# First norm's scaling moved from VectorE to GpSimd, and the router's steps made for two batches at once

### What does this kernel compute?

```python
x = _layernorm(x + attention(x))        # 16 heads, rope, causal softmax
x = _layernorm(x + cross(x, ctx_1024))  # two crossed attentions, mixed by a sigmoid gate
x = _layernorm(x + ffn(x))              # 16 experts; each takes its 512 best tokens

# in the ffn:
rms = sqrt(mean(xf * xf) + EPS)
xn = xf / rms * norm_weight
logits = xn @ router_weight.T + router_bias
probs = softmax(logits)                 # over the 16 experts
_, idx = top_k(logits.T, top_k)
```

### What does the change do?

GpSimd makes the scaling of x1 itself, for each batch right behind the power that makes its root, with a small operation (`hold_pool`) between. The step for the first batch (root and scaling) moves on GpSimd from ahead of the rope of batch 0 to behind it; on VectorE the moments of the first batch move from slot 0 to slot 1. The router's addition, maximum, reciprocal and two products, made once for each batch before, are made once for a pair; their products are now tensor by tensor, with the reciprocal broadcast, and the semaphores count pairs where they counted batches.

```diff
...
@@ -271,9 +271,9 @@
 
             dve.memset(dve_pad[:], 0.0)
 
-        def hold_pool(pool):
-
-            pool.tensor_tensor(pool_pad[:], eps_col[0:1, :], eps_col[0:1, :], ALU.add)
+        def hold_pool(pool, place=0):
+
+            pool.tensor_tensor(pool_pad[:, place:place + 1], eps_col[0:1, :], eps_col[0:1, :], ALU.add)
 
         block = ctx.enter_context(nc.Block())
 
...
@@ -501,7 +501,12 @@
                 need(pool, var1_ready, n + 1)
                 pool.tensor_tensor(rstd1[:, j], mv1[:, j, 1:2], eps_col[:], ALU.add).then_inc(pool1, 1)
                 need(pool, pool1, n + 1)
-                pool.tensor_tensor(rstd1[:, j], rstd1[:, j], minus_half[:], ALU.pow).then_inc(rstd1_ready, 1)
+                pool.tensor_tensor(rstd1[:, j], rstd1[:, j], minus_half[:], ALU.pow).then_inc(rstd1_made, 1)
+                need(pool, kept, g)
+                need(pool, x1T_done, g)
+                need(pool, rstd1_made, n + 1)
+                hold_pool(pool, 1 + j)
+                pool.tensor_scalar(x1[:, j], pre1[:, j], mv1[:, j, 0:1], rstd1[:, j], ALU.subtract, ALU.mult).then_inc(x1_ready, 1)
 
             def norm2_roots(g):
 
...
@@ -537,9 +542,9 @@
                     pool.wait_ge(first_loaded, 16 * len(FIRST_LOADS))
                 if isinstance(i, int) and i == 0:
                     pool.wait_ge(later_loaded, 16 * len(LATER_LOADS))
-                norm1_root(i - 1, 0)
                 rope_products_of(i + 1, 0)
                 rope_sums(i + 1, 0)
+                norm1_root(i - 1, 0)
                 split_x(i + 1, 1)
                 split_context(i - 1)
                 gate_ends(i - 2, 0)
...
@@ -598,7 +603,7 @@
                 if j == 0:
 
                     need(pe, v_ready, G * g)
-                    need(pe, lg_step, G * (g - 3))
+                    need(pe, lg_step, g - 3)
                 else:
                     need(pe, v_ready, G * g + 1)
                     need(pe, x1T_copied, g - 1)
...
@@ -850,7 +855,7 @@
                 if not exists(g):
                     return
 
-                need(pe, lg_step, G * (g + 1))
+                need(pe, lg_step, g + 1)
                 if exists(g + 4):
                     need(pe, qkb_ready, G * (g + 5))
                 else:
...
@@ -1062,8 +1067,8 @@
                 if not exists(g):
                     return
                 n = G * g + j
-                need(act, row_ready, n - 1)
-                need(act, lmax_ready, n + 1)
+                need(act, row_ready, g)
+                need(act, lmax_ready, g + 1)
                 act.activation(lexp[:, j], lg[:, j], ACT.Exp, bias=lmax[:, j], accum_out=lsum[:, j]).then_inc(lexp_ready, 1)
 
             def logitsT_out(g):
...
@@ -1203,20 +1208,10 @@
                 dve.tensor_tensor(pre1[:, j], bank[3 + j][:, 0:D], xb[:, j], ALU.add).then_inc(pre1_ready, 1)
                 need(dve, pre1_ready, n + 1)
                 dve.bn_stats(stats[:, 0], pre1[:, j]).then_inc(stats1, 1)
-                need(dve, rstd1_ready, n - 1)
+                need(dve, x1_ready, n - 1)
                 need(dve, stats1, n + 1)
                 hold_dve(dve)
                 dve.bn_aggr(mv1[:, j], stats[:, 0]).then_inc(var1_ready, 1)
-
-            def norm1(g, j):
-                if not exists(g):
-                    return
-                n = G * g + j
-
-                need(dve, kept, g)
-                need(dve, x1T_done, g)
-                need(dve, rstd1_ready, n + 1)
-                dve.tensor_scalar(x1[:, j], pre1[:, j], mv1[:, j, 0:1], rstd1[:, j], ALU.subtract, ALU.mult).then_inc(x1_ready, 1)
 
             def x1T_low(g):
                 if not exists(g):
...
@@ -1319,26 +1314,27 @@
                 need(dve, rrms_ready, g + 1)
                 dve.scalar_tensor_tensor(row[:, j, 0:D], x2[:, j], rrms2[:, j], nw[:], ALU.mult, ALU.mult).then_inc(xn_ready, 1)
 
-            def router_maximum(g, j):
-                if not exists(g):
-                    return
-                n = G * g + j
-                need(dve, lexp_ready, n - 1)
+            def router_maximum(g):
+                if not exists(g):
+                    return
+                both = [P, G, E]
+                need(dve, lexp_ready, G * g)
                 need(dve, lgT_done, g)
                 need(dve, lg_done, G * (g + 1))
-                dve.tensor_tensor(lg[:, j], bank[5][:, D + j * E:D + (j + 1) * E], br[:], ALU.add).then_inc(lg_step, 1)
-                need(dve, lg_step, n + 1)
-                dve.tensor_reduce(out=lmax[:, j], in_=lg[:, j], axis=AX_X, op=ALU.max, negate=True).then_inc(lmax_ready, 1)
-
-            def router_probs(g, j):
-                if not exists(g):
-                    return
-                n = G * g + j
-                need(dve, lexp_ready, n + 1)
-                dve.reciprocal(lrec[:, j], lsum[:, j]).then_inc(lrec_ready, 1)
-                need(dve, lrec_ready, n + 1)
-                dve.tensor_scalar(row[:, j, D:ROW], lexp[:, j], lrec[:, j], None, ALU.mult)
-                dve.tensor_scalar(probs[:, bass.ts(n, 1), :].rearrange("p o e -> p (o e)"), lexp[:, j], lrec[:, j], None, ALU.mult).then_inc(row_ready, 1)
+                dve.tensor_tensor(lg[:], bank[5][:, D:D + G * E].rearrange("p (j e) -> p j e", j=G), br[:].unsqueeze(1).to_broadcast(both),
+                                  ALU.add).then_inc(lg_step, 1)
+                need(dve, lg_step, g + 1)
+                dve.tensor_reduce(out=lmax[:], in_=lg[:], axis=AX_X, op=ALU.max, negate=True).then_inc(lmax_ready, 1)
+
+            def router_probs(g):
+                if not exists(g):
+                    return
+                both = [P, G, E]
+                need(dve, lexp_ready, G * (g + 1))
+                dve.reciprocal(lrec[:], lsum[:]).then_inc(lrec_ready, 1)
+                need(dve, lrec_ready, g + 1)
+                dve.tensor_tensor(row[:, :, D:ROW], lexp[:], lrec[:].to_broadcast(both), ALU.mult)
+                dve.tensor_tensor(probs[:, bass.ts(g, G), :], lexp[:], lrec[:].to_broadcast(both), ALU.mult).then_inc(row_ready, 1)
 
             def body(i):
                 for s in range(G * UNITS):
...
@@ -1347,8 +1343,7 @@
                         values_out(i - 2, 0, 0)
                     if s == 2:
                         v_out(i, 1)
-                        for j in range(G):
-                            router_maximum(i - 3, j)
+                        router_maximum(i - 3)
                     if s == 3:
                         qkT_low(i + 1, 0)
                     if s == 4:
...
@@ -1361,12 +1356,11 @@
                     maxima(*unit(i, s + 2))
                     if s == 0:
                         values_out(i - 2, 1, 0)
-                        norm1_stats(i - 1, 0)
                         cross_maxima(i - 2, 0)
                     if s == 1:
                         normalise_heads(i - 1, 1)
                         cross_maxima(i - 2, 1)
-                        norm1(i - 1, 0)
+                        norm1_stats(i - 1, 0)
                     if s == 2:
                         cross_reciprocal(i - 2, 0)
                         heads_low(i - 1, 1)
...
@@ -1374,10 +1368,8 @@
                         norm1_stats(i - 1, 1)
                         cross_reciprocal(i - 2, 1)
                     if s == 4:
-                        for j in range(G):
-                            router_probs(i - 3, j)
+                        router_probs(i - 3)
                         v_out(i + 1, 0)
-                        norm1(i - 1, 1)
                         gate_out(i - 2, 0)
                     if s == 5:
                         normalise_heads(i, 0)
```

More of the change, by code:

```diff
@@ L108, in decoder_attention @@
         eps_col = sb("eps_col", [P, 1])
-        pool_pad = sb("pool_pad", [1, 1])
+        pool_pad = sb("pool_pad", [1, 1 + G])
         dve_pad = sb("dve_pad", [1, 1])
@@ L214, in decoder_attention @@
         pool1 = sem("pool1")
-        rstd1_ready = sem("rstd1_ready")
+        rstd1_made = sem("rstd1_made")
         x1_ready = sem("x1_ready")
@@ L394, in body @@
                         n = G * (i - 3) + j
-                        need(sp, row_ready, n + 1)
+                        need(sp, row_ready, i - 2)
                         sp.dma_start(rows_dram[:, bass.ts(n, 1), :], row[:, j:j + 1, :]).then_inc(row_stored[j], 16)
```

### What does the profiler show before the change?

One profiled execution on the slowest core, in us unless ns is written; L12 is line 12 of the kernel. 1 busy time (PEld: TensorE's weight loads), 2 busy tenths in 40 slices (PEclk: granted clock), 3 DMA queues, 4 the chain that ended last, 5 costly groups with the idle time before them and its releaser, 6 DMA issues. The chain is left out here.

```text
span 1839.6 us, 41854 instructions
## 1 busy us (share of the span) xinstructions
PE 1539.8 (84%) x12466; PEld 1375.9 (75%) x12466; DVE 1443.0 (78%) x3491; ACT 955.1 (52%) x2607; POOL 1072.2 (58%) x1467
## 2 busy tenths in 40 slices
PE   5899999999999999999999999411559999989950
PEld 4788888888888888888988888300448888778840
DVE  4688888888888888888888887588848777877735
ACT  3566666666656666666666665200334334433417
POOL 4556666666666666656656753100078888888733
PEclk9999999999999999999999999755779999999975
DMA  5424334334333333433333441100045545454428
GB/s 183 129 85 130 118 98 129 113 103 122 115 108 116 117 112 110 120 115 106 115 123 106 115 116 37 49 0 0 4 141 132 137 117 137 112 136 112 109 46 343
DMA packets 152994, 203.22 MB, mean 110 GB/s; under 512 B 27937, under 2 KB 130209, under 8 KB 147185
## 3 DMA queue, kind: packets, MB, share of 16 engines
q1 hardware_dynamic: 136880, 176.88, 30.9%
q0 software_dynamic: 14336, 17.35, 5.5%
q10 hardware_dynamic: 1728, 8.39, 1.1%
HBM read 134.28 MB, written 68.26 MB: 110 GB/s over the span
## 5 line engine op out<-in xcount | busy, mean ns | idle before, releaser
L935 ACT ACTIVATE probs_a<-bank,nmax 128x128 f32<-128x128 f32 x1024 | 297.8, 400 | 14.6 <-DVE nmax L1165 12.1
L1916 PE MATMUL cbank<-xeT,w 128*128 128x512 f32 x768 | 196.0, 413 | 33.1 <-ACT h_full L1970 27.7
L1970 ACT ACTIVATE h_full<-cbank,b 128x512 f32<-128x512 f32 x128 | 88.0, 688 | 239.3 <-PE cbank L1916 180.8
L1916 PEld LDWEIGHTS cbank<-xeT,w 128*128 128x128 f32 x768 | 149.8, 198 | 74.3 <-ACT h_full L1970 33.5
L1933 PE MATMUL cbank<-w,h 128*128 128x256 f32 x1536 | 185.1, 280 | 0.6 <-DVE h L2014 0.6
L1933 PEld LDWEIGHTS cbank<-w,h 128*128 128x128 f32 x1536 | 181.9, 188 | 1.8 <-DVE h L2014 1.0
L1165 DVE TENSOR_REDUCE nmax<-bank 128x4 f32<-128x512 f32 x256 | 174.6, 682 | 8.2 <-PE bank L624 5.7
L639 PE MATMUL bank<-ident,probs_a 128*128 128x128 f32 x1024 | 155.0, 274 | 0.8 <-ACT probs_T L945 0.7
L624 PE MATMUL bank<-kstack,qstack 128*128 128x256 f32 x512 | 151.5, 377 | 0.0
L639 PEld LDWEIGHTS bank<-ident,probs_a 128*128 128x128 f32 x1024 | 123.4, 142 | 13.7 <-ACT probs_T L945 1.2
L2012 DVE CAST h<-h_full 128x512 fp32r<-128x512 f32 x128 | 92.5, 722 | 39.9 <-ACT h_full L1970 39.3
(11 more groups left out here) (267 smaller groups left out, 4507.3 us busy)
## 6 DMA issues: line engine op xcount, KB each, us to landing
qk_halves<-qkT SPq DMA_DIRECT2D x64, 512.0 KB, 2.8
w_raw<-in_w SPq DMA_DIRECT2D x32, 1024.0 KB, 4.9
qstack<-qk_halves SPq DMA_DIRECT2D x192, 128.0 KB, 2.9
kstack<-qk_halves SPq DMA_DIRECT2D x384, 64.0 KB, 2.9
normed_rows<-row SPq DMA_DIRECT2D x64, 136.0 KB, 1.9
xT_raw<-in_xT SPq DMA_DIRECT2D x64, 128.0 KB, 2.5
xb<-in_x SPq DMA_DIRECT2D x32, 256.0 KB, 2.8
cT_raw<-in_cT SPq DMA_DIRECT2D x32, 256.0 KB, 3.2
```

The source lines that it names most:

```text
L935: last = act.activation(probs_a[:, t, h], bank[t % 2][:, h * T:(h + 1) * T], ACT.Exp, bias=nmax[:, UNITS * j + t, h:h + 1])
L1916: last = pe.matmul(bank[m % 2][:], w1[:, k, a, c, m * P:(m + 1) * P], xeT[:, b, c, :], start=(s == 0 and c == 0), stop=(s == 2 and c == DC ...
L1970: act.activation(h_full[:, m % 2], bank[m % 2][:], ACT.Gelu, bias=b1[:, k, m:m + 1]).then_inc(gelu_ready, 1)
```

### What were the times without the change?

| what | value |
| --- | --- |
| median of 3 runs | 1837.71 us |
| profiled execution | 1841.6 us, span 1839.6 us |
| mean granted TensorE clock | 0.93 of full |
| busy over the span: TensorE, VectorE, ScalarE, GpSimd | 84%, 78%, 52%, 58% |
| 600 to 900 us, busy: TensorE, VectorE, ScalarE, GpSimd | 292.13, 259.87, 195.82, 186.90 us |
| 600 to 900 us, granted clock | 1.00 |
| VectorE's scaling of x1 (L1219), 600 to 900 us | 17 times, mean 904 ns |
| VectorE's router steps there: L1329, L1331, L1338, L1340, L1341 | mean 166, 170, 152, 312, 506 ns |
| GpSimd's power for the first root (L504), same stretch | 17 times, mean 559 ns |

### What was expected?

TensorE was taken as the loop's limit (292 of 300 us busy). Shorter waits for the first roped tile and qkb, less a new second-tile wait, gave 0.25 to 0.45 us a pair, 8 to 14 over 31 pairs, taken as 10: 1828 us (1817 to 1840).

### What happened to the run time?

The edit cost 1.9% of the run time.

The changed kernel takes 1874.99 us (median of 4 runs, 1870.1 to 1876.62) against 1837.59 us before: 1.0191 times the time of before, 95% interval 1.0172 to 1.021, 37 us slower. The profiled execution took 1870.1 us, with a span of 1868.3 us. Against the profiled execution of before, the part up to the last pair's logits grew from 1181.0 to 1216.2 us; what follows it, which the change leaves alone, took 652.0 us instead of 658.6 us, and between 652 and 659 us in all the traces. So the two spans differ by 28.7 us only, and the loss in the loop is 35 us.

The account below looks back on a forecast made before the run.

Parts of the forecast that it names:

- TensorE is the limit and VectorE's saving pays only through waits: Pair loop: TensorE busy 292 of 300 us, standing about 0.4 us a pair for the roped tile, 0.5 for qkb.
- some 2 us: VectorE's forecast saving a pair, from the two scalings at 0.90 us and half of the router's small operations.
- The wait for the first batch's roped tile: TensorE's wait of about 0.4 us a pair goes, with GpSimd's first root moved behind the rope products.
- GpSimd's scaling takes 0.4 to 0.75 us: Second batch's scaling on GpSimd, straight ahead of the second rope: 0.4 to 0.75 us, plus 0.2 us for the hold.
- Only the second scaling delays the second rope: Second roped tile moves from 740.99 to 741.6 to 742.0, wanted at 741.67; TensorE waits 0.1 to 0.4 us.
- The strongest other way that the prediction named: GpSimd's scaling about 1.2 us, split and context load held up: net 0.5 us a pair lost, 1853 us; slower: 0.14.
- The chain to qkb: x1T, gate, second norm's roots and rows move 0.4 us earlier with TensorE's transposes of x1; qkb wait shrinks.
- the first gain: TensorE's wait of about 0.4 us a pair for the first batch's roped tile, forecast to go.

### Why was the prediction wrong?

The forecast was a gain of 10 us; the kernel lost 37 us. The main cause: GpSimd takes 1.22 us for each scaling of x1, and it makes two of them in series ahead of the second batch's rope. The first delays the split of x, with it the load of the next context, and all of GpSimd's work behind that; the second stands right before the rope. Together they bring the second roped tile 3.9 us later than with both on VectorE, against 2.1 us of slack, and TensorE, the limit of the loop, stands 1.9 us a pair longer (0.65 for x1, 1.20 for the tile), of which some 0.7 us comes back where it no longer waits for VectorE's qkb, ahead of its transposes of the normed rows. A pair went from 34.83 to 35.96 us. With both scalings put back on VectorE and the rest of the change kept, the kernel took 1847.13 us instead of 1874.99. With 64 of 256 columns scaled on GpSimd, all else alike in the loop, it took 1849.0 us.

- **TensorE is the limit and VectorE's saving pays only through waits: right.** VectorE does 63.6 us less, 2.0 us a pair, and waits instead. (That is the "some 2 us" of the forecast; the two scalings and half of the router's steps, from which it was said to come, add up to 3.1 us by the kernel before's own rows.) The router's merge alone, on the kernel before, changed nothing (ratio 0.9999, 0.9984 to 1.0015).
- **The wait for the first batch's roped tile (what the rope leaves of q and k, for TensorE to transpose) goes: right, but its worth was wrong.** The wait did go: TensorE's stretch up to that tile went from 0.77 to 0.22 us. It had run beside a chain of the cross attention: TensorE transposes the cross probabilities, ScalarE copies them and works through its list up to the mixed products, and TensorE transposes these. That distance was 4.23 us before and 4.19 us with the wait gone; TensorE stood for ScalarE's copies instead, about as long. The step left out was to ask what TensorE waits for next if this wait is shorter.
- **GpSimd's scaling takes 0.4 to 0.75 us: mis-sized.** It was taken from a one-input copy (0.39 us) and a two-input operation (0.74 us); it measured 1.22 us. The GPSIMD Engine Reference of the Trainium skill (4.1, Engine selection) says that one-input operations run roughly at line rate there; the copy of 256 columns at 0.39 us, as long as VectorE's undisturbed scaling of as many columns, agrees, this one-input operation with two per-partition scalars doesn't, and the measurement decides.
- **Only the second scaling delays the second rope, by 0.6 to 1.0 us: wrong in kind.** The first one counts as well, through the split of x and the context's load: alone on GpSimd it brings the tile 1.88 us later, and the second alone 1.51 us. With the first alone back on VectorE the kernel took 1844.3 us, with the second alone back 1849.93 us, each free of the loss within the noise. The forecast also kept the second rope where it was, although the new order, with both scalings on VectorE, brings its end 1.1 us earlier (20.62 instead of 21.70 us after TensorE's first transpose of a normed row); in the kernel before the slack at that tile was 1.0 us, not 2.1. The strongest other way that the prediction named (1.2 us, and the split and the context held up, 1853 us) is this mechanism; it put the net loss at 0.5 us a pair, and it was 1.1 us.
- **The chain to qkb (x1T, gate, second norm, rows) moves 0.4 us earlier: wrong.** It starts at TensorE's transposes of x1, which did not move earlier (19.55 us after the first transpose of a normed row with both scalings on VectorE, 19.53 us before), since the first gain had been absorbed ahead of them. In the changed kernel the wait for qkb did vanish (1.51 to 0.83 us in its stretch), because TensorE itself came later; that gave back 0.68 us of the loss.
- **Not forecast: the new order costs by itself.** With the order alone changed and both scalings on VectorE the kernel took 1843.68 us, 1.004 times before (1.0023 to 1.0056). GpSimd's later steps come 1.1 us earlier and meet VectorE's operations on two SBUF tensors on the chain to qkb: the second norm's sum (pre from diff and base) went from 0.63 to 0.85 us. That the meeting is what makes it longer is argued, not tried alone. The page Perfetto Trace Analysis of the Trainium skill (Optimizing Scalar/DVE Operations) warns that the two engines share an SBUF read port, so that moving work between them might not help; the longer operations on both sides agree (0.85 us where the same sum of the other batch takes 0.42 us, and 1.06 us for GpSimd's subtraction in the split of x, which otherwise takes 0.73 us).

### What carries over to other kernels?

When a fixed-order engine is given a longer operation, count the delay along its whole list up to the next thing that the limiting engine takes from it, loads that a freed buffer triggers included, and set the sum against that slack: here either of two operations alone cost nothing beyond the noise, and both together cost 28 us. Before a wait of the limiting engine is counted as gain, look which other chain ends just behind it; equal distances between its instructions with and without the wait tell that it was covered. Price an operation that moves to GpSimd by the same form of operation there, not by a copy of the same size.

### What did the runs show of the hardware?

GpSimd's scaling with two per-partition scalars took 575 ns for 64 columns and 1219 ns for 256, so 644 ns for 192 columns, 3.4 ns a column, and by the same line (an estimate from two sizes) some 0.36 us before the first column. Its copies of 256 and 512 columns took 0.39 and 0.60 us, 0.8 ns a column. VectorE's scaling of 256 columns took 0.39 us where GpSimd stood still (in the kernel with the order alone); in the kernel before it took 0.59 us for the first batch and 1.26 us for the second, both beside GpSimd's rope products.
